# Four shared banks for score maxima and value products in a cross-attention stage, with the value parts added by GpSimd

### What does this kernel compute?

```python
q = (x @ Wq).reshape(b, n, N_HEADS, HEAD_DIM)
k, v = jnp.split(ctx @ Wkv, 2, axis=-1)
...
q = apply_axial_rope(q, pos_map)
k = apply_axial_rope(k, ctx_pos_map)
logits = jnp.einsum('bqhd,bkhd->bhqk', q, k) * scale
w = jax.nn.softmax(logits, axis=-1)
attn = jnp.einsum('bhqk,bkhd->bqhd', w, v)
return attn.reshape(b, n, N_HEADS * HEAD_DIM) @ Wout + bout
```

### Which lines change?

The three ring banks and the output's bank become one ring of four, which the maxima and the values share in the order of TensorE's list: maxima 0 and 1, values, maxima 2 and 3. Both score pairs now stand ahead of the maxima. Each quarter's values are a product by themselves; ScalarE copies each into SBUF (the first into the output's buffer, the others into `parts`), and GpSimd adds the three parts of a group to the first. One of two buffers for the rows of reciprocals goes, the bias shares the room of a later row block, the store of the output comes behind the sending of the shift, and the reciprocals come one quarter later.

```diff
+        ring_ps = [ps(f"ring{i}", [P, S]) for i in range(4)]
+        QUARTER = GROUP + 1
         def ring(g, q, h):
-            return ring_ps[((g - early.AHEAD) * KT * GROUP + q * GROUP + h) % 3]
+            c = (g - early.AHEAD) * KT + q
+            return ring_ps[(QUARTER * c + (0, 1, 3, 4)[h]) % 4]
+        def values_bank(c):
+            return ring_ps[(QUARTER * (c + 1) + 2) % 4]
...
 # GpSimd
+            def add_part(g, k):
+                n = (KT - 1) * g + k - 1
+                pool.wait_ge(part_copied, g * KT + k + 1)
+                wait_count(pool, part_added, n)
+                nc.gpsimd.tensor_tensor(outT[g % 2][:], outT[g % 2][:], parts[n % 2][:], ALU.add).then_inc(part_added, 1)
             for g in range(GROUPS):
+                if g:
+                    if g - 1 + AHEAD < GROUPS:
+                        split_shift(g - 1 + AHEAD)
+                    add_part(g - 1, 2)
                 if g < TILES:
-                    nc.gpsimd.tensor_tensor(x[:, g, :], x[:, g, :], bout[:], ALU.add)
+                    nc.gpsimd.tensor_tensor(x[:, g, :], x[:, g, :], bout, ALU.add)
                 elif g < TILES + DK:
                     split_weight(g - TILES)
+                if g:
+                    add_part(g - 1, 3)
                 if g >= 4 and g % 2 == 0:
                     scale((g - 4) // 2)
-                if g + AHEAD < GROUPS:
-                    split_shift(g + AHEAD)
+                add_part(g, 1)
+            add_part(GROUPS - 1, 2)
+            add_part(GROUPS - 1, 3)
...
 # the DMA queue
             def store_out(g):
-                sp.wait_ge(out_copied, g + 1)
+                sp.wait_ge(part_added, (KT - 1) * (g + 1))
                 sp.dma_start(out_dram[g], outT[g % 2][:]).then_inc(out_stored[g % 2], DMA)
...
 # TensorE
                 for h in heads:
-                    wait_count(pe, max_read, (g - AHEAD) * KT * GROUP + q * GROUP + h - 2)
+                    c = (g - AHEAD) * KT + q
+                    if h == 0:
+                        wait_count(pe, max_read, (c - 1) * GROUP + 2)
+                    elif h == 1:
+                        wait_count(pe, part_copied, c - 1)
+                    elif h == 2:
+                        wait_count(pe, max_read, c * GROUP)
+                    else:
+                        pe.wait_ge(max_read, c * GROUP + 1)
...
             def values(g, k):
-                pe.wait_ge(exp_done, (g * KT + k) * 2 + 2)
-                if k == 0:
-                    pe.wait_ge(out_clear, 1)
-                    wait_count(pe, out_copied, g)
+                c = g * KT + k
+                pe.wait_ge(exp_done, 2 * c + 2)
+                pe.wait_ge(max_read, min(GROUP * c + 3, GROUP * (GROUPS - AHEAD) * KT))
+                wait_count(pe, part_copied, c - 3)
                 for h in range(GROUP):
-                    last = nc.tensor.matmul(out_ps[h * PAD:h * PAD + VCOLS, :], v[:, k, g, h * VCOLS:(h + 1) * VCOLS],
-                                            probs[k][:, h, :], start=(k == 0), stop=(k == KT - 1))
-                if k == KT - 1:
-                    last.then_inc(out_ready, 1)
+                    last = nc.tensor.matmul(values_bank(c)[h * PAD:h * PAD + VCOLS, :], v[:, k, g, h * VCOLS:(h + 1) * VCOLS],
+                                            probs[k][:, h, :], start=True, stop=True)
+                last.then_inc(part_ready, 1)
...
                 for k in range(KT):
                     scores(g, k, 0)
+                    scores(g, k, 1)
                     maxima(g + AHEAD, k, 0, 1)
-                    scores(g, k, 1)
-                    maxima(g + AHEAD, k, 2)
                     if k:
                         values(g, k - 1)
                     elif g:
                         values(g - 1, KT - 1)
-                    maxima(g + AHEAD, k, 3)
+                    maxima(g + AHEAD, k, 2, 3)
...
 # ScalarE
+            def copy_part(c):
+                g, k = c // KT, c % KT
+                n = (KT - 1) * g + k - 1
+                act.wait_ge(part_ready, c + 1)
+                if k == 0:
+                    wait_count(act, out_stored[g % 2], DMA * (g // 2))
+                else:
+                    wait_count(act, part_added, n - 1)
+                to = outT[g % 2] if k == 0 else parts[n % 2]
+                nc.scalar.activation(to[:], values_bank(c)[:], ACT.Copy).then_inc(part_copied, 1)
             for g in range(GROUPS):
-                exponentials(g, 0, 0)
-                exponentials(g, 0, 1)
-                if g:
-                    copy_out(g - 1)
-                for k in range(1, KT):
+                for k in range(KT):
                     exponentials(g, k, 0)
                     exponentials(g, k, 1)
-            copy_out(GROUPS - 1)
+                    if g or k:
+                        copy_part(g * KT + k - 1)
+            copy_part(GROUPS * KT - 1)
```

More of the change, by code:

```diff
@@ L1894, in phase_rope_attention1 @@
         rinv = [sb(f"rinv{i}", [P, PAD]) for i in range(2)]
-        rinv_rows = [sb(f"rinv_rows{i}", [P, S]) for i in range(2)]
-        bout = sb("bout", [P, D])
+        parts = [sb(f"parts{i}", [P, S]) for i in range(2)]
+        rinv_rows = sb("rinv_rows", [P, S])
+        bout = wout.rows[:, TILES - 1, :]
         st_ps = [ps(f"st{i}", [P, 2, S]) for i in range(2)]
-        out_ps = ps("out", [P, S])
-        ring_ps = [ps(f"ring{i}", [P, S]) for i in range(3)]
+        ring_ps = [ps(f"ring{i}", [P, S]) for i in range(4)]
+        QUARTER = GROUP + 1
         def ring(g, q, h):
-            return ring_ps[((g - early.AHEAD) * KT * GROUP + q * GROUP + h) % 3]
+            c = (g - early.AHEAD) * KT + q
+            return ring_ps[(QUARTER * c + (0, 1, 3, 4)[h]) % 4]
+        def values_bank(c):
+            return ring_ps[(QUARTER * (c + 1) + 2) % 4]
         slot_set = [sem(f"slot_set{s}") for s in range(RING)]
         shift_in, SHIFTS, AHEAD = early.shift_in, early.SHIFTS, early.AHEAD
-        bout_in, out_clear = sem("bout_in"), sem("out_clear")
+        bout_in = sem("bout_in")
         max_ready, max_read = sem("max_ready"), sem("max_read")
@@ L1911, in phase_rope_attention1 @@
         scores_ready, exp_done = sem("scores_ready"), sem("exp_done")
-        out_ready, out_copied = sem("out_ready"), sem("out_copied")
+        part_ready, part_copied, part_added = sem("part_ready"), sem("part_copied"), sem("part_added")
         rinv_made, out_done = sem("rinv_made"), sem("out_done")
@@ L1935, in scale @@
                 pool.wait_ge(rinv_in[i % 2], DMA * (i // 2 + 1))
-                nc.gpsimd.tensor_tensor(raw_rows(i), raw_rows(i), rinv_rows[i % 2][:], ALU.mult).then_inc(out_done, 1)
+                nc.gpsimd.tensor_tensor(raw_rows(i), raw_rows(i), rinv_rows[:], ALU.mult).then_inc(out_done, 1)
             def split_shift(g):
@@ L1984, in fetch_rinv @@
                 sp.wait_ge(rinv_stored[i % 2], DMA * (i // 2 + 1))
-                wait_count(sp, out_done, i - 1)
-                sp.dma_start(rinv_rows[i % 2][:], rinv_dram[i].rearrange("(h c) n -> h (c n)", c=HD).unsqueeze(1)
+                wait_count(sp, out_done, i)
+                sp.dma_start(rinv_rows[:], rinv_dram[i].rearrange("(h c) n -> h (c n)", c=HD).unsqueeze(1)
                              .to_broadcast([2 * GROUP, HD, S])).then_inc(rinv_in[i % 2], DMA)
             sp.dma_start(wout.raw, io["L1_xattn_Wout"].rearrange("(k p) n -> p k n", p=P)).then_inc(wout.loaded, DMA)
-            sp.dma_start(bout[:], io["L1_xattn_bout"].rearrange("(a n) -> a n", a=1).to_broadcast([P, D])).then_inc(bout_in, DMA)
+            sp.dma_start(bout, io["L1_xattn_bout"].rearrange("(a n) -> a n", a=1).to_broadcast([P, D])).then_inc(bout_in, DMA)
             sp.wait_ge(slot_set[3], 2)
@@ L2006, in _ @@
                     early.store_shift(sp, g + 1)
+                    early.send_shift(sp, g + 1, (g + 1) % RING)
                 if g:
                     store_out(g - 1)
-                if g + 1 < GROUPS:
-                    early.send_shift(sp, g + 1, (g + 1) % RING)
                 if g >= 2 and g % 2 == 0:
@@ L2044, in maxima @@
                         pe.wait_ge(kqv_in[s], (g // RING + 1) * LOADS * DMA)
-                    wait_count(pe, max_read, (g - AHEAD) * KT * GROUP + q * GROUP + h - 2)
+                    c = (g - AHEAD) * KT + q
[7 more added lines that the diff above has]
+                        pe.wait_ge(max_read, c * GROUP + 1)
                     early.maximum(nc, g, s, q, h, ring(g, q, h)).then_inc(max_ready, 1)
             def values(g, k):
-                pe.wait_ge(exp_done, (g * KT + k) * 2 + 2)
-                if k == 0:
-                    pe.wait_ge(out_clear, 1)
-                    wait_count(pe, out_copied, g)
+                c = g * KT + k
+                pe.wait_ge(exp_done, 2 * c + 2)
+                pe.wait_ge(max_read, min(GROUP * c + 3, GROUP * (GROUPS - AHEAD) * KT))
+                wait_count(pe, part_copied, c - 3)
                 for h in range(GROUP):
```

(16 more changed lines are left out.)

### What did one profiled run look like?

The page is one execution under the profiler, slowest core; times in us unless marked ns, Lnnn a source line. Parts: engine busy times, 40 slices in busy tenths (PEclk is TensorE's granted clock), DMA queues, the critical chain, the costliest instruction groups (busy, mean ns, idle before and its releaser), DMA issues. The chain is left out here.

```text
span 1693.3 us, 24518 instructions
## 1 busy us (share of the span) xinstructions
PE 1571.1 (93%) x8240; PEld 1157.2 (68%) x8240; DVE 1055.8 (62%) x1917; ACT 748.4 (44%) x1168; POOL 481.4 (28%) x474
## 2 busy tenths in 40 slices
PE   6987789999968978999999979899999999999998
PEld 5776689999956754333333346678888888888886
DVE  5877733222238978999999945655555557454446
ACT  5654323333225435777777753443333332323232
POOL 1120023323226862122211023242233233333332
PEclk8999789999988988999999989999999999999999
DMA  8995326654245765555555421452333345422221
GB/s 278 340 342 212 106 82 229 240 200 158 81 172 171 252 182 146 123 127 127 129 124 129 105 66 80 168 180 86 128 99 118 127 177 204 163 93 70 72 69 50
DMA packets 127896, 254.17 MB, mean 150 GB/s; under 512 B 49232, under 2 KB 63184, under 8 KB 119072
## 3 DMA queue, kind: packets, MB, share of 16 engines
q1 hardware_dynamic: 121536, 232.16, 42.9%
q0 software_dynamic: 6240, 20.45, 3.7%
HBM read 284.02 MB, written 102.63 MB: 228 GB/s over the span
## 5 line engine op out<-in xcount | busy, mean ns | idle before, releaser
L1356 DVE TENSOR_REDUCE early_top<-r_ring 128x1 f32<-128x512 f32 x480 | 300.1, 680 | 24.2 <-PE r_ring L1365 20.8
L2094 ACT ACTIVATE r_probs<-r_st 128x1024 f32<-128x1024 f32 x256 | 247.7, 1022 | 72.9 <-PE r_st L2032 71.9
L48 PE MATMUL f_bank<-late_xnT,late_weights 128*128 128x512 f32 x1056 | 252.5, 392 | 0.0
L48 PEld LDWEIGHTS f_bank<-late_xnT,late_weights 128*128 128x128 f32 x1056 | 196.7, 188 | 41.0 <-issue 0.7
L2864 DVE TENSOR_TENSOR attn_rows<-attn_rows,f_bank 128x512 f32<-128x512 f32 x132 | 90.8, 688 | 193.9 <-PE f_bank L48 130.8
L48 PE MATMUL m_bank<-w_place,m_xT 128*128 x936 | 168.4, 329 | 3.0 <-DVE m_xT L1247 3.0
L48 PEld LDWEIGHTS m_bank<-w_place,m_xT 128*128 128x128 f32 x936 | 153.6, 190 | 6.8 <-issue 3.6
L2858 ACT ACTIVATE attn_rows<-f_bank 128x512 f32<-128x512 f32 x132 | 78.9, 598 | 178.9 <-PE f_bank L56 124.4
L1365 PEld LDWEIGHTS r_ring<-early_slots 48*128 48x128 f32 x352 | 59.0, 184 | 128.9 <-DVE early_top L1356 123.9
L3069 POOL TENSOR_TENSOR wout_split<-attn_rows,wout_split 128x512 fp32r<-128x512 f32 x66 | 85.6, 1297 | 187.0 <-ACT wout_split L3045 187.0
L1365 PE MATMUL r_ring<-early_slots 48*128 48x512 f32 x352 | 130.6, 448 | 6.6 <-DVE early_top L1356 0.3
(11 more groups left out here) (342 smaller groups left out, 2730.5 us busy)
## 6 DMA issues: line engine op xcount, KB each, us to landing
w_place<-expert_split SPq DMA_DIRECT2D x72, 1408.0 KB
w_place<-expert_split SPq DMA_DIRECT2D x36, 1024.0 KB
late_w_dram<-late_weights SPq DMA_DIRECT2D x11, 1920.0 KB, 6.3
expert_split<-w_place SPq DMA_DIRECT2D x10, 1408.0 KB, 9.0
w_place<-expert_split SPq DMA_DIRECT2D x36, 384.0 KB
late_weights<-late_w_dram SPq DMA_DIRECT2D x11, 1024.0 KB, 5.1
late_weights<-late_w_dram SPq DMA_DIRECT2D x11, 896.0 KB, 4.8
early_slots<-y_rows SPq DMA_DIRECT2D x16, 512.0 KB, 6.5
```

Source lines behind the costliest of these rows:

```text
L48: last = nc.tensor.matmul(out, l, r, start=(i == 0), stop=(i == len(passes) - 1))
L1356: return nc.vector.tensor_reduce(self.top[g % 2][:, q, h:h + 1], bank[:], AXIS_X, ALU.max, negate=True)
L2094: nc.scalar.activation(probs[k][:, 2 * pair:2 * pair + 2, :], st_ps[pair][:], ACT.Exp, scale=SCALE).then_inc(exp_done, 1)
```

### How fast was the old version?

| | |
|---|---|
| time, median of 3 runs | 1695.37 us (1694.77 to 1697.47) |
| time of the profiled execution | 1694.99 us, span 1693.3 us |
| exponentials of this stage, first to last start | 646.0 to 988.2 us |
| 740 to 820 us: TensorE busy | 77.96 of 80 us |
| 740 to 820 us: VectorE busy | 75.36 of 80 us |
| 740 to 820 us: ScalarE busy | 61.63 of 80 us |
| 740 to 820 us: GpSimd busy | 16.90 of 80 us |

### What happened to the run time?

Slower: a run takes 1.1% more time than it did.

The kernel became slower: 1715.77 us (1713.35 to 1718.63, 4 runs) against 1696.42 us before (1694.77 to 1698.06, 4 runs), a ratio of 1.0114 with a 95% interval of 1.0095 to 1.0132. The profiled execution has a span of 1715.0 us.

A forecast was written before the change was run, and what follows sets the result against it. VectorE was to bound the kernel at 2.53 us a quarter: 19 us saved, less 1.5 us for copies and 1.3 us for the last addition, about -16 us net; with 2 us left for waits, 1681 us (1674 to 1692).

The forecast's parts named there:

- the loop of VectorE and TensorE: Attention stage: fourth maximum stands behind the values product, which awaits the third's bank; VectorE idles 0.21 us per 2.69 us quarter.
- The size of that gain: Attention quarters: 2.48 us of maxima plus about 0.05 us gives 2.53 us; 120 quarters save 0.16 us each, 19 us.
- the way to lose: Second maximum waits for ScalarE's copy; quarter stretches to 2.75 us, costing 7 us plus 3 at the end, 1705 us; slower 0.13.
- ScalarE's cycle with a copy: Each quarter on ScalarE: 1.82 us to the copy's start, next exponential 0.48 us later; 2.30 us, under VectorE's time.
- GpSimd's additions: Three per group at some 1.28 us fit in over 10 us; only the last, 1.3 us, delays the output's last store.
- The copies' price at the end: Last eight quarters, without maxima and bound by ScalarE: the added copies cost 1.5 us in all.
- The 0.2 us a copy: Last eight quarters: each added ScalarE copy costs about 0.2 us, the basis of the 1.5 us.
- The sum: Whole kernel: 19 us saved, less 1.5 us for copies and 1.3 us for the last addition, net about -16 us.
- 2 us for all waits that remain: Whole kernel: allowance of 2 us for remaining waits, set against the net gain of about 16 us.

The follow-up runs named there:

- the run with the older rows: The changed kernel, but the fetch of output rows and sums reads the pair before, without waiting for the store just issued; 1691.82 us, ratio to before 0.9992.

### Why was the prediction wrong?

The prediction was 1681 us, faster by about 15 us; the kernel took 1715.77 us against 1696.42 us, slower by 1.1%.

**The main cause.** The change also moved the output's store behind the sending of the shift in the DMA queue. Directly behind that store the queue fetches, in every second group, the rows that it writes, and it stands still until they have landed; so the next loads and the next store of the shift come late: from 660 to 960 us that store was issued up to 3.9 us after VectorE's transpose, and 0.03 us after it in the kernel before. TensorE then waits for the shift at the first scores of about every second group: 34.4 us in all, against 3.0 us before. With the store put back into its old place alone, everything else of the change kept, the kernel took 1681.83 us. So that one move costs 33.9 us in the changed kernel (31 us if each is set against the kernel before in its own runs). In the old kernel the same move alone costs 13.3 us (1707.27 against 1693.95 us).

**That the loop of VectorE and TensorE would break: right.** It was forecast that values between the second and the third maximum, and a fourth bank, take away VectorE's pause of 0.21 us in each quarter. In groups that the shift reached in time they do; 16 maxima ran in 9.61 us without one.

**The size of that gain: too small.** A quarter was put at 2.53 us, with VectorE's four maxima at 2.48 us. An undisturbed group takes 9.7 us, 2.42 us for a quarter. The 2.48 us was the time from the start of the first of four to the end of the last; in a run of 16 they start 0.60 us apart, though each shows some 0.68 us. When each group took the shift rows of the group before, so that hardly any came late, the kernel took 1669.96 us: this is what the engines' part of the change is worth, 24 us below the old kernel, where about 15 us were reckoned. So it is luck that 1681.83 us, with the store put back, is next to the forecast: the larger gain and the 12 us that late shifts still cost there cancel.

**That the banks shared with ScalarE would be the way to lose: wrong.** The way to a slower kernel was seen in the wait of a quarter's second maximum for ScalarE's copy of an earlier values product out of the bank that they share. From 660 to 960 us TensorE's weight loads for the maxima waited 1.6 us in all for that copy. ScalarE's cycle with a copy, reckoned at 2.30 us, was 2.30 us in the last quarters, where it is alone, and GpSimd's additions took 1.29 us each and in that stretch no wait of another engine for them is listed. The copies' price at the end was sized rightly: from the first to the last start of an exponential in the last eight quarters it was 15.3 us before and 16.9 us after, and 1.5 us more was forecast. The 0.2 us a copy behind that forecast, though, is in none of the rows that it names, where the next exponential starts 0.48 us after a copy.

**The step that failed** is the one that was not taken. The sum went through TensorE, VectorE, ScalarE and GpSimd and not through the DMA queue, though the change moves a line there; it left 2 us for all waits that remain, and the waits for the shift alone were 34.4 us. The old trace held the warning: the queue had little time to give. In the 300 us from 660 to 960 us of the kernel before it had 63 us of rest, 41.6 us of waiting for VectorE's transpose and 21.5 us for TensorE to free a buffer for the loads (2.3 us a group), and a shorter group takes from that rest as well. In the changed kernel 16 us of it were left. The shift's way, from VectorE's transpose through a store and a second transfer to the scores, has to fit into what a group leaves after its first quarter. With groups of 10.76 us it did; with groups of 9.7 us and a queue held up by its own store it did not. That both bear on it is seen in the numbers: the move costs 13.3 us at the old length of a group and 33.9 us at the new one, and with the store in its old place the shorter group alone still loses 12 us to late shifts (1681.83 against 1669.96 us).

**The price of a wait was higher than the wait.** After a pause of 5.03 us TensorE's granted clock was 0.50 for 5 us, 1.2 GHz where it has 2.4 otherwise, and that group took 7.2 us more than an undisturbed one. The Trainium skill, in "TensorE: Matmul & The Clock Gate", section "HAM oscillation — how this bites in real kernels", tells of such a kernel, in which waits for DMA drop the clock and the next tile starts cold; the trace agrees here, with 0.50 behind the pause and 0.98 in the 5 us after that. Shorter waits cost clock too: from 660 to 960 us the clock stood at 0.50 for 38 us in all, in eight stretches that began in or behind waits of 1.0 to 5.0 us. It was 4 us in the kernel before and 2 us when each group took the shift rows of the group before.

**What stays open.** How the loss divides between the late issue of the shift's store and its slow landing behind the loads. With the fetch reading rows that had long been stored, the shift's store was issued at most 1.4 us after the transpose and the kernel took 1691.82 us, 24 us less than with the change as it is; but directly behind the loads the store still needed 4.7 to 6.3 us to land. That the eight loads go ahead of it was not taken away by itself. Nor is it known why putting the output's store back won 10 us more (1681.83 us) than taking that wait away.

### What carries over to other kernels?

A queue that issues transfers in order is an engine like the others: count its issues and waits for one cycle of the loop, and treat every moved line in it as a change of its critical path. Put a store whose landing is awaited soon ahead of another wait, so that both run at once. When a change makes a cycle shorter, look for chains that go once around it, here 8 to 11 us through DRAM (from the end of VectorE's transpose to the first scores, 794.02 to 801.90 and 861.85 to 873.04 us in the changed kernel), and ask whether they still fit.

### What did the runs show of the hardware?

- From 660 to 970 us of the kernel after, the shift's store of 16 KB was ready to be sent on 1.9 to 2.6 us after its issue when the queue had had 1.3 us of rest or more before it, 4.5 to 5.9 us after it directly behind the eight loads, and 3.4 to 3.7 us after it where the fetch of the reciprocals' rows stood between them, with no rest. One of the first kind, with 1.4 us of rest:

```profile
782.39 0.59 SPq L2004 DMA_DIRECT2D r_rinv_rows<-rinv_rows  x1
784.38 0.56 SPq L1374 DMA_DIRECT2D shift_rows<-early_shiftT  x1
786.76 0.53 SPq L1382 DMA_DIRECT2D early_slots<-shift_rows  x2
```

  The Trainium skill says in "DMA: Bandwidth & Descriptors", section "Queues, rings and completion order", that each DMA engine takes up a ring's descriptors in ring order; the longer times behind the loads agree with that. Which of the transfers ahead the small store pays for, no run here shows.
- VectorE's maxima over 128x512 show 0.68 us each, but start 0.60 us apart when nothing holds them up; four in a row look like 2.48 us and cost 2.40.
- TensorE's clock was lost after the pause of 5.03 us (0.50 for 5 us), but it also fell to 0.50 behind a wait of only 1.04 us (which ended at 779.00 us; 0.50 from 780 to 782 us), and it stayed at 1.00 behind one of 1.85 us (which ended at 848.28 us). So in these runs the length of the wait alone doesn't say whether the clock falls. A mean over 80 us hides it: in the run with the older rows it was 0.97 to 0.98, with four falls to 0.50 from 660 to 960 us, 14 us in all.
